# A fused block on eight cores: q's matrix placed before the Toeplitz blocks, taps, scans and a weight split reordered in the middle stage

## The chip, the cores and the metric

One Trainium2 chip, all eight cores. Each core works on one batch element of 1,024 tokens and 128 channels, with nothing shared between cores. The metric is the device time in microseconds of the slowest core.

## The reference, cut to what matters

Three residual stages follow one another: half a feed-forward network, a long-convolution mixer with its own gated network, and the same half feed-forward network again. The middle stage is what the change touches:

```python
z = rmsnorm(u) @ in_proj_w.T
z_pre = conv3(z) + short_b            # depthwise, 3 taps
x2, x1, v = split(z_pre, 3)
h = sum(residues * exp(log_poles * t))
xv = x1 * v
y = (causal_conv(xv, h) + xv * D_skip) * x2
y = y @ out_proj_w.T + u
zm = rmsnorm(y, post_norm_w)
mlp = gelu(zm @ l1_w.T) * (zm @ l2_w.T) @ l3_w.T
x = x + y + mlp
```

## The kernel before

All five engines run one hand-written list of instructions each, in order, and they are tied together by semaphores only. A wait in such a list holds everything behind it on the same engine. The 1,024 tokens go in four steps (NB) of 256.

The long convolution is done in chunks of 32 tokens (C = 32). Within a chunk the impulse response is a Toeplitz block, held for each channel in `t_mat`; four transfers (L314) gather these blocks from a small array in memory. Across chunks a state of 16 poles a channel is carried. "State products" (L503) form each chunk's contribution with `v_mat`; `scan` on VectorE (L1050, two groups) carries it along; the state is split into a high and a low 16-bit part (`state_split_hi` on ScalarE, `state_lo_part` on VectorE, L1056); and the "q products" (L528) add it to the output with `q_mat`. Eight transfers (L320) place the blocks of `q_mat` out of `q_pairs`, whose low half GpSimd computes (L1282, `q_ready`).

TensorE's order in this stage: projections with taps (L412, L413, L416) and x2's projection (L445 to L447) for the four steps, with the transposes of the next step's input between them (L334); the state products; the Toeplitz products (L514); a wait for `q_placed`; four products of ones (`keep_warm`, L452), whose result nobody reads; the q products, each group after `state_split` and `state_rest`; a wait for `mlp_w_ready`; four more products of ones; then the output projection (L540).

x2 takes its third tap on ScalarE (`last_tap`, L723, one for each half of the tokens) and its other two on VectorE (`add_taps`, L1042, 512 columns each). VectorE's order after the products of x1 and v (`gate_xv` L949, `transpose_xv` L955): `decay_c` (L1025), `ln_shift` (L1028), the low part of the last quarter of `xvT` (L1032), taps 1 and 0 of the first half, scan 0, tap 1 of the second half, scan 1, low part of state 0, tap 0 of the second half, low part of state 1. Then it turns y in pieces (`turn_y`, L1070), gates it with x2 (`gate_y`, L1077) and sums it.

GpSimd takes inverse roots (L1199, among them `mix_root(i)`, which the normalisation of step i needs), makes the low part of q, scales and splits the weights of the gated network (`l12_lo`, shown as l_lo, L1292, `mlp_w_ready`) and the low parts of `xvT` (L1227).

Of the kernel before, what the change touches and what calls it, by code (L numbers as in the profile page):

```python
# [7 lines left out]
ALU = mybir.AluOpType  # L8
# [3 lines left out]
P = 128  # L12
# [6 lines left out]
S = 16  # L19
# [7 lines left out]
NB = TILES // T4  # L27
C = 32
NC = L // C
NCB = BT // C  # L30
PIECES = NB - 1 + T4
QUADS = P // C
NM = C // 2
HALF = QUADS * S
# [23 lines left out]
def macaron_core(nc, x, w1t, w2t, smalls, pole_rows, residue_rows, mix_w, mlp_w, out):  # L58
    with ExitStack() as ctx:
# [227 lines left out]
        @block.sync  # L287
        def _(sp):
            half = TILES // 2
            sp.dma_start(xres[:, 0:T4, :], x[:, 0:T4, :]).then_inc(x_loaded[0], 16)  # L290
            sp.dma_start(sm[:, 0:B2_AT], smalls[:, 0:B2_AT]).then_inc(small_loaded, 16)
            sp.dma_start(w1s[:], w1t).then_inc(w1_loaded, 16)
            sp.dma_start(xres[:, T4:half, :], x[:, T4:half, :]).then_inc(x_loaded[1], 16)
            sp.dma_start(w2s[:], w2t).then_inc(w2_loaded, 16)
            sp.dma_start(res_rows[:], residue_rows).then_inc(residues_loaded, 16)
            sp.dma_start(xres[:, half:TILES, :], x[:, half:TILES, :]).then_inc(x_loaded[2], 16)
            sp.dma_start(sm[0:2, B2_AT:SMALL_COLS], smalls[0:2, B2_AT:SMALL_COLS]).then_inc(b2_loaded, 16)
            sp.dma_start(mixw[:], mix_w).then_inc(mix_loaded, 16)
            sp.dma_start(mlpw[:], mlp_w).then_inc(mlp_loaded, 16)


            sp.wait_ge(v_zeroed, 1)
            sp.wait_ge(v_ready, 1)
            for q in range(QUADS):
                rq = slice(q * C, (q + 1) * C)
                sp.dma_start(v_mat[rq, :, q * S:(q + 1) * S], v_all[rq]).then_inc(v_placed, 16)
            sp.wait_ge(impulse_ready, 1)
            sp.dma_start(impulse_dram[:, :], impulse[:]).then_inc(impulse_stored, 16)
            sp.wait_ge(t_zeroed, ZERO_PIECES)
            sp.wait_ge(impulse_stored, 16)  # L310
            for q in range(QUADS):
                rq = slice(q * C, (q + 1) * C)
                src = bass.AP(impulse_dram, q * C * HW, [[1, C], [HW, C], [1, C]])
                sp.dma_start(t_mat[rq, :, rq], src).then_inc(t_placed, 16)  # L314
            sp.wait_ge(q_zeroed, 1)
            sp.wait_ge(q_ready, 1)
            for h in range(2):
                for q in range(QUADS):
                    rq = slice(h * HALF + q * S, h * HALF + (q + 1) * S)
                    sp.dma_start(q_mat[rq, :, q * C:(q + 1) * C], q_pairs[rq]).then_inc(q_placed, 16)  # L320

            for i in range(NB):

                for tiles in out_pieces(i):
                    sp.wait_ge(resid_done, NB + i + 1 + tiles.start % T4)
                    sp.dma_start(out[:, tiles, :], xres[:, tiles, :]).then_inc(out_stored, 16)
            sp.wait_ge(out_stored, 16 * PIECES)

        @block.tensor
        def _(pe):  # L330
# [118 lines left out]
            def keep_warm(ps, products):  # L449

                for _ in range(products):
                    pe.matmul(ps, ones_h[:, 0:P], ones_h[:], start=True, stop=True)  # L452
# [63 lines left out]

            pe.wait_ge(q_placed, 16 * 2 * QUADS)
            pe.wait_ge(scanned, 2)
            keep_warm(ps_warm, 4)
            for g in range(2):  # L520
                pe.wait_ge(state_split, g + 1)
                pe.wait_ge(state_rest, g + 1)
# [28 lines left out]
            def gate_up(i, f):  # L551
                j = i * NG + f
                if f == 0:
                    pe.wait_ge(z_lo, i + T4)
                if j >= 3:
                    pe.wait_ge(glu_done, j - 2)
                elif j == 1:

                    pe.wait_ge(y_sum, 4)
                for part, m in enumerate((f, NG + f)):  # L560
                    o = ps_l12[j % 3][0:GP, part, :]
                    pe.matmul(o, l12_hi[:, m, :], zT_hi[:, i % 2, :], start=True, stop=False)  # L562
                    pe.matmul(o, l12_hi[:, m, :], zT_lo[:, i % 2, :], start=False, stop=False)  # L563
                    last = pe.matmul(o, l12_lo[:, m, :], zT_hi[:, i % 2, :], start=False, stop=True)  # L564
                last.then_inc(l12_mm, 1)
# [10 lines left out]
                        last = pe.matmul(o, gg[:, i, f, cut], l3[:, f, :], start=f == 0, stop=f == NG - 1)  # L576
                last.then_inc(l3_mm, 1)

            pe.wait_ge(mlp_w_ready, 1)
            keep_warm(ps_warm, 4)  # L580
            project_out(0)
            project_out(1)
# [36 lines left out]
        def _(act):  # L619
# [59 lines left out]
            def split_xvT(i):  # L679
                act.wait_ge(xvT_done, i + 1 if i < NB - 1 else PIECES)  # L680
                at = slice(i * NCB, (i + 1) * NCB)
                act.activation(xvT_hi[:, :, at], xvT[:, :, at], ACT.Copy).then_inc(xvT_split, 1)
# [36 lines left out]
            def last_tap(h):  # L719

                act.wait_ge(x2_stored, (h + 1) * NB // 2)
                first = h * L // 2
                act.activation(x2T[:, first:first + L // 2], x2_raw[:, K - 1 + first:K - 1 + first + L // 2],  # L723
                               ACT.Identity, bias=sbc[:, 0:1], scale=tap_x2[:, K - 1:K]).then_inc(x2_tap, 1)

            for i in range(1, NB):
                copy_v(i)
                if i + 1 < NB:
                    mix_split_hi(i + 1)
                store_x2(i - 1)  # L730
                if i == 1:
                    mix_norm(3)
                else:
                    split_xvT(i - 2)
            split_xvT(NB - 2)
            last_tap(0)
            split_xvT(NB - 1)
            store_x2(NB - 1)
            last_tap(1)
# [64 lines left out]
        def _(dve):  # L804
# [146 lines left out]
            def transpose_xv(p):  # L951

                at, _ = xv_piece(p)
                dve.wait_ge(xv_done, p + 1)
                dve.transpose(xvT[:, :, at.start // C:at.stop // C].rearrange("p c k -> p k c"),  # L955
                              xv[:, at].rearrange("p (k t) -> p k t", t=C)).then_inc(xvT_done, 1)
# [55 lines left out]
            gate_xv(1)  # L1012
            transpose_xv(0)
            transpose_xv(1)
            mix_split_lo(3)
            gate_xv(2)
            transpose_xv(2)

            for p in range(NB - 1, PIECES):
                gate_xv(p)  # L1020
            for p in range(NB - 1, PIECES):
                transpose_xv(p)

            dve.wait_ge(decay_exp, 1)
            dve.tensor_copy(decay_c[:, :, 1:NC], decay[:].unsqueeze(2).to_broadcast([P, NM, NC - 1]))\  # L1025
                .then_inc(decay_ready, 1)
            dve.wait_ge(ln_rstd, 1)
            dve.scalar_tensor_tensor(ln_shift[:], mv[:, MIX, :, 0], -1.0, r_ln[:], ALU.mult, ALU.mult)\  # L1028
                .then_inc(ln_shift_ready, 1)
            dve.wait_ge(xvT_split, NB)  # L1030
            last_at = slice((NB - 1) * NCB, NB * NCB)
            dve.tensor_tensor(xvT_lo[:, :, last_at], xvT[:, :, last_at], xvT_hi[:, :, last_at], ALU.subtract)\  # L1032
                .then_inc(xvT_rest, 1)

            def add_taps(h, *ks):
                first = h * L // 2
                for k in ks:
                    if k == 1:
                        dve.wait_ge(x2_tap, h + 1)
                    else:  # L1040
                        dve.wait_ge(x2_second, h + 1)
                    dve.scalar_tensor_tensor(x2T[:, first:first + L // 2], x2_raw[:, first + k:first + k + L // 2],  # L1042
                                             tap_x2[:, k:k + 1], x2T[:, first:first + L // 2], ALU.mult, ALU.add)\
                        .then_inc(x2_second if k == 1 else x2_done, 1)

            def scan(g):
                dve.wait_ge(state_mm, g + 1)
# [8 lines left out]
                dve.scalar_tensor_tensor(state_lo[:, at], state[:, at], 1.0 / STATE_SCALE, state_hi[:, at], ALU.mult,  # L1056
                                         ALU.subtract).then_inc(state_rest, 1)

            add_taps(0, 1, 0)
            scan(0)  # L1060
            add_taps(1, 1)
            scan(1)
            state_lo_part(0)
            add_taps(1, 0)
            state_lo_part(1)

            def turn_y(p):

# [120 lines left out]
        def _(pool):  # L1189
# [86 lines left out]
            mix_root(1)  # L1276
            link(pool.tensor_scalar(wx2_hi[:], wprime[:, 0:D], 1.0, 1.0, ALU.mult, ALU.mult))
            pool.tensor_tensor(wx2_lo[:], wprime[:, 0:D], wx2_hi[:], ALU.subtract).then_inc(wx2_ready, 1)
            mix_root(2)
            mix_root(3)  # L1280
            pool.wait_ge(q_hi, 1)
            pool.tensor_tensor(q_parts[:, :, :, 1], q_all[:, :, :], q_parts[:, :, :, 0], ALU.subtract).then_inc(q_ready, 1)  # L1282

            pool.wait_ge(mlp_loaded, 16)
            link(pool.tensor_scalar(l12s, l12s, postw, 1.0, ALU.mult, ALU.mult))
# [3 lines left out]
            pool.wait_ge(ln_var, NB)  # L1289
            inverse_root(r_ln, var_ln, slice(0, TILES)).then_inc(ln_rstd, 1)  # L1290
            split_xvT_lo(0)
            pool.tensor_tensor(l12_lo[:], l12, l12_hi[:], ALU.subtract).then_inc(mlp_w_ready, 1)  # L1292
            for i in range(1, NB - 1):
                split_xvT_lo(i)

            def z_root(i):
                pool.wait_ge(squared, i + 1)
# [81 lines left out]
```

## Time and profile before

| | us |
|---|---|
| median of three runs | 84.05 (83.7 to 84.55) |
| profiled execution, its own time | 84.24 |
| span of its slowest core (core 5) | 82.5 |
| spans of the eight cores | 79.2 to 82.5 |
| TensorE busy on core 5 | 70.0 (85%) |
| VectorE busy | 66.5 (81%) |
| ScalarE busy | 51.2 (62%) |
| GpSimd busy | 40.4 (49%) |

The time of an execution is 1.74 us more than the span of its slowest core. Times within a core count from that core's first instruction. SPq is the queue of SyncE, which issues the transfers; PEld is TensorE's loading of weights.

### The profile page before, as it was taken

Reading aid. Unit: us, or ns where it says so; the run is one execution under the profiler, and the core shown is the slowest. Engines: PE = TensorE matmul, PEld = TensorE weight load, DVE = VectorE, ACT = ScalarE, POOL = GpSimd, SP = SyncE. Lnnn points to the kernel's source line nnn. Section 1 sums busy time; section 2 is a strip of 40 time slices with the busy share of each in tenths; the row PEclk is TensorE's granted clock in tenths of the full one; section 3 lists DMA queues with packets and bytes.
Section 4 is the critical chain, followed back from the end, with each engine's and each line's share of the span. In section 5 each row is a group of like instructions: output and inputs, shape, how many; then the busy total and the mean of one; then the engine's idle time right before and its main releaser. Section 6 shows DMA issues by size and latency. Waiting matters only on the chain.

```text
span 82.5 us, 2103 instructions; the slowest of 8 cores (79.2 to 82.5 us)
## 1 busy us (share of the span) xinstructions
PE 70.0 (85%) x760; PEld 58.4 (71%) x760; DVE 66.5 (81%) x213; ACT 51.2 (62%) x133; POOL 40.4 (49%) x62
## 2 busy tenths in 40 slices
PE   3872995599999999999699867959989999999960
PEld 2402663289997999799598735759979999679840
DVE  4953999999579998666999398789798988997770
ACT  3816591967287999964969512745360699858700
POOL 6661069857075558979700003690620305976800
PEclk9999999999999999999999999999999999999999
DMA  1379975500000000188121000000000000002203
GB/s 15 84 160 316 375 275 77 62 4 16 0 0 8 0 0 4 19 136 138 31 50 24 0 8 4 0 0 0 0 12 0 0 0 0 0 0 68 68 18 109
DMA packets 12678, 4.29 MB, mean 52 GB/s; under 512 B 10998, under 2 KB 11896, under 8 KB 12668
## 3 DMA queue, kind: packets, MB, share of 16 engines
q1 hardware_dynamic: 12660, 4.15, 20.8%
q8 instruction: 6, 0.10, 0.6%
q10 hardware_dynamic: 8, 0.01, 0.2%
q14 instruction: 4, 0.03, 0.2%
HBM read 3.07 MB, written 0.56 MB: 44 GB/s over the span
## 4 chain that ended last, share of the span: by engine, by line
PE 52%; DVE 22%; issue 10%; POOL 9%; ACT 4%; POOLq 0%; DVEq 0%; ACTq 0%
PE bank L383 10%; PE bank L576 4%; PE bank L334 3%; POOL rstd L1199 3%; PE banks L514 3%; PE bank L412 3%; PE bank L413 3%; PE bank L416 3%; PE banks L355 3%; POOL r_z L1199 3%; DVE bn L819 3%; PE bank L503 2%; PE banks L356 2%; DVE quad_of L966 2%; DVE h_lo L868 2%
## 5 line engine op out<-in xcount | busy, mean ns | idle before, releaser
L1199 POOL TENSOR_TENSOR rstd<-var,mhalf 128x2 f32<-128x2 f32 x12 | 9.2, 763 | 21.7 <-DVE var L833 15.8
L383 PE MATMUL bank<-w_wide,h 128*128 128x128 f32 x64 | 11.9, 315 | 0.0
L651 ACT ACTIVATE h<-banks,small_in 128x256 f32<-128x256 f32 x20 | 8.3, 481 | 3.0 <-PE banks L356 3.0
L383 PEld LDWEIGHTS bank<-w_wide,h 128*128 128x128 f32 x64 | 9.7, 218 | 0.1
L1199 POOL TENSOR_TENSOR r_z<-z_ss,mhalf 128x2 f32<-128x2 f32 x4 | 2.9, 714 | 13.3 <-DVE sq L1091 8.7
L779 ACT ACTIVATE g<-bank 112x256 f32<-112x256 f32 x12 | 4.6, 384 | 6.2 <-PE bank L564 5.5
L842 DVE TENSOR_SCALAR xn<-xres,mv,rstd 128x128 f32<-128x128 f32 x16 | 7.2, 491 | 1.2 <-POOL rstd L1199 0.8
L355 PE MATMUL banks<-xnT_hi,w 128*128 128x256 f16 x24 | 7.1, 325 | 1.1 <-DVE xnT_lo L858 1.0
L452 PE MATMUL bank<-ones_h 128*128 128x256 f16 x29 | 6.3, 362 | 1.3 <-DVE ones_h L959 1.3
L356 PE MATMUL banks<-xnT_lo,w 128*128 128x256 f16 x24 | 7.1, 323 | 0.0
L562 PE MATMUL bank<-zT_hi,l_hi 128*112 128x256 f16 x24 | 6.6, 274 | 0.0
L563 PE MATMUL bank<-zT_lo,l_hi 128*112 128x256 f16 x24 | 6.5, 272 | 0.0
L564 PE MATMUL bank<-zT_hi,l_lo 128*112 128x256 f16 x24 | 6.5, 272 | 0.0
L576 PE MATMUL bank<-mlpw,gg 112*128 112x128 f32 x48 | 6.1, 277 | 0.3 <-DVE gg L1114 0.3
L372 PE MATMUL bank<-w,h_hi 128*128 128x128 f16 x32 | 6.0, 227 | 0.5 <-DVE h_lo L868 0.4
L868 DVE TENSOR_TENSOR h_lo<-h,h_hi 128x256 f16<-128x256 f32 x9 | 5.8, 647 | 0.4 <-ACT h_hi L654 0.3
L576 PEld LDWEIGHTS bank<-mlpw,gg 112*128 112x128 f32 x48 | 5.7, 192 | 0.6 <-DVE gg L1114 0.6
L373 PE MATMUL bank<-w,h_lo 128*128 128x128 f16 x32 | 5.9, 225 | 0.0
L819 DVE BATCH_NORM_STATS2 bn<-xres 128x6 f32<-128x128 f32 x24 | 5.7, 278 | 0.2
L412 PE MATMUL bank<-xinT_hi,wk_hi 128*128 128x256 f16 (+1 forms) x24 | 5.4, 266 | 0.0
L413 PE MATMUL bank<-xinT_hi,wk_lo 128*128 128x256 f16 (+1 forms) x24 | 5.4, 265 | 0.0
L1114 DVE TENSOR_TENSOR gg<-bank,g 112x256 f32<-112x256 f32 x12 | 4.9, 418 | 0.6 <-ACT g L779 0.4
(171 smaller groups left out, 219.8 us busy)
## 6 DMA issues: line engine op xcount, KB each, us to landing
mlpw<-mlp_w SPq DMA_DIRECT2D x1, 592.0 KB, 7.8
mixw<-mix_w SPq DMA_DIRECT2D x1, 576.0 KB, 6.6
t_mat<-impulse_dram SPq DMA_DIRECT2D x4, 128.0 KB, 3.7
out<-xres SPq DMA_DIRECT2D x3, 128.0 KB, 2.1
xres<-x SPq DMA_DIRECT2D x2, 128.0 KB, 4.0
w_raw<-w1t SPq DMA_DIRECT2D x1, 256.0 KB, 5.3
w_raw<-w2t SPq DMA_DIRECT2D x1, 256.0 KB, 5.0
res_rows<-residue_rows SPq DMA_DIRECT2D x1, 256.0 KB, 5.2
```

What stands on the lines that cost most here:

```text
L355: pe.matmul(o, w1[:, cut], xnT_hi[:, n % 2, :], start=True, stop=False)
L356: pe.matmul(o, w1[:, cut], xnT_lo[:, n % 2, :], start=False, stop=True).then_inc(up_done, 1)
L383: pe.matmul(o, h32[:, n % 2, f, cut], w2_wide[:, f - 1 if f else 0, :], start=False, stop=False)
L412: pe.matmul(o, wk_hi[:, k, wc], xinT_hi[:, at.start + k:at.stop + k], start=k == 0, stop=False)
L413: pe.matmul(o, wk_lo[:, k, wc], xinT_hi[:, at.start + k:at.stop + k], start=False, stop=False)
L562: pe.matmul(o, l12_hi[:, m, :], zT_hi[:, i % 2, :], start=True, stop=False)
L576: last = pe.matmul(o, gg[:, i, f, cut], l3[:, f, :], start=f == 0, stop=f == NG - 1)
L651: act.activation(h32[:, n % 2, f, :], ps, ACT.Gelu, bias=bias).then_inc(gelu_done, 1)
L819: last = dve.bn_stats(bn[:, which, t, :], xres[:, t, :])
L842: last = dve.tensor_scalar(dst[:, t, :], xres[:, tile, :], mv[:, which, tile, 0:1], rstd[:, which, tile:tile + 1], ALU.subtract, ALU.mult)
L868: dve.tensor_tensor(h_lo[:, n % 2, f, :], h32[:, n % 2, f, :], h_hi[:, n % 2, f, :], ALU.subtract)\
L1199: return pool.tensor_tensor(dst[:, at], src[:, at], mhalf[:, at], ALU.pow)
```

## The change

Five edits, all in the order of things; only the four products of ones are left out.

- On SyncE the eight transfers of `q_mat`, with their waits for `q_zeroed` and `q_ready`, stand ahead of the four of `t_mat`.
- GpSimd makes the low part of q ahead of `mix_root(2)` and `mix_root(3)`. `l12_lo` moves behind its parts of `xvT` and waits until both low parts of the state are done.
- TensorE loses the four products of ones ahead of the q products. `mlp_w_ready` is waited for ahead of the first `gate_up`; ahead of the output projection it waits for the load of those weights only.
- ScalarE runs `last_tap(0)` one step earlier.
- VectorE runs `decay_c` before the last two steps' work, tap 1 of x2's first half and `ln_shift` ahead of the last two products of x1 and v, tap 0 of the first half behind them, then both scans and both low parts of the state, and last both taps of the second half.

```diff
@@ sync
             sp.dma_start(impulse_dram[:, :], impulse[:]).then_inc(impulse_stored, 16)
+            sp.wait_ge(q_zeroed, 1)
+            sp.wait_ge(q_ready, 1)
+            for h in range(2):
+                for q in range(QUADS):
+                    rq = slice(h * HALF + q * S, h * HALF + (q + 1) * S)
+                    sp.dma_start(q_mat[rq, :, q * C:(q + 1) * C], q_pairs[rq]).then_inc(q_placed, 16)
             sp.wait_ge(t_zeroed, ZERO_PIECES)
             sp.wait_ge(impulse_stored, 16)
...
-            sp.wait_ge(q_zeroed, 1)
-            sp.wait_ge(q_ready, 1)
-            for h in range(2):
-                for q in range(QUADS):
...
@@ tensor
             pe.wait_ge(scanned, 2)
-            keep_warm(ps_warm, 4)
...
+                if j == 0:
+                    pe.wait_ge(mlp_w_ready, 1)
...
-            pe.wait_ge(mlp_w_ready, 1)
+            pe.wait_ge(mlp_loaded, 16)
             keep_warm(ps_warm, 4)
@@ scalar
+                if i == 2:
+                    last_tap(0)
             split_xvT(NB - 2)
-            last_tap(0)
@@ vector
             transpose_xv(1)
+            dve.wait_ge(decay_exp, 1)
+            dve.tensor_copy(decay_c[:, :, 1:NC], ...).then_inc(decay_ready, 1)
             mix_split_lo(3)
             gate_xv(2)
             transpose_xv(2)
...
+            add_taps(0, 1)
+            dve.wait_ge(ln_rstd, 1)
+            dve.scalar_tensor_tensor(ln_shift[:], ...).then_inc(ln_shift_ready, 1)
+            for p in range(NB - 1, PIECES):
+                gate_xv(p)
+            for p in range(NB - 1, PIECES):
+                transpose_xv(p)
+            add_taps(0, 0)
+            dve.wait_ge(xvT_split, NB)
...
-            add_taps(0, 1, 0)
             scan(0)
-            add_taps(1, 1)
             scan(1)
             state_lo_part(0)
-            add_taps(1, 0)
             state_lo_part(1)
+            add_taps(1, 1, 0)
@@ gpsimd
+            pool.wait_ge(q_hi, 1)
+            pool.tensor_tensor(q_parts[:, :, :, 1], ...).then_inc(q_ready, 1)
             mix_root(2)
             mix_root(3)
-            pool.wait_ge(q_hi, 1)
-            pool.tensor_tensor(q_parts[:, :, :, 1], ...).then_inc(q_ready, 1)
...
             split_xvT_lo(0)
-            pool.tensor_tensor(l12_lo[:], l12, l12_hi[:], ALU.subtract).then_inc(mlp_w_ready, 1)
             for i in range(1, NB - 1):
                 split_xvT_lo(i)
+            pool.wait_ge(state_rest, 2)
+            pool.tensor_tensor(l12_lo[:], l12, l12_hi[:], ALU.subtract).then_inc(mlp_w_ready, 1)
```

## Rows read from the trace of the kernel before

**Rows 1.** Spans and granted clock of two of the eight cores.

```profile
core 0: 82.3 us, clock 0.959
core 5: 82.5 us, clock 1.000
```

**Rows 2.** The page, part 4: shares of the chain that ended last.

```profile
PE 52%; DVE 22%; issue 10%; POOL 9%; ACT 4%; POOLq 0%; DVEq 0%; ACTq 0%
```

**Rows 3.** Timeline of core 0, TensorE then VectorE, behind the Toeplitz products.

```profile
44.56 0.61 PE L452 MATMUL bank<-ones_h 128*128 128x256 f16 x4 [1.31 <-DMA q_mat<-q_pairs]
...
46.51 0.51 DVE L1070 STREAM_TRANSPOSE yT<-banks 128x128 f32<-128x128 f32 x2 [2.22 <-PE banks L528]
```

**Rows 4.** Timeline of TensorE inside the q products: core 2, then core 5.

```profile
45.63 0.21 PE L528 MATMUL banks<-state_lo,q_mat 64*128 64x31 f16 x2 [1.55 <-issue]
...
46.58 0.19 PE L528 MATMUL banks<-state_lo,q_mat 64*128 64x31 f16 x2 [0.23 <-issue]
```

**Rows 5.** Windows of core 0 (PE, PEld, DVE, ACT, POOL, then clock) after the turn.

```profile
47.20:60.00 12.80, 12.13 (x80) 10.93 (x80) 10.68 (x32) 5.38 (x24) 5.46 (x8) 0.76 0.00 1
```

**Rows 6.** Timeline of core 5, TensorE.

```profile
30.26 0.38 PE L334 MATMUL bank<-ident,xin 128*128 128x128 f32 x2
...
40.26 2.06 PE L503 MATMUL bank<-xvT,v_mat 128*64 128x32 f32 x64 [0.74 <-DVE xvT L955]
42.25 0.19 PE L514 MATMUL banks<-xvT_hi,t_mat 128*128 128x32 f16 x1
...
44.68 0.60 PE L452 MATMUL bank<-ones_h 128*128 128x256 f16 x4
45.21 0.19 PE L528 MATMUL banks<-state_hi,q_mat 64*128 64x31 f16 x2
```

**Rows 7.** Timeline of core 5, VectorE.

```profile
19.69 1.10 DVE L842 TENSOR_SCALAR xn<-xres,mv,rstd 128x128 f32<-128x128 f32 x2
...
29.24 0.60 DVE L842 TENSOR_SCALAR xin<-xres,mv,rstd 128x128 f32<-128x128 f32 x2
...
32.18 1.03 DVE L937 SCALAR_TENSOR_TENSOR mix_shift<-mv,rstd 128x2 f32<-128x2 f32 x1
...
41.17 1.52 DVE L1042 SCALAR_TENSOR_TENSOR x2T<-x_raw,small_in,x2T 128x512 f32<-128x512 f32 x2
...
43.86 0.68 DVE L1050 TENSOR_TENSOR_SCAN state<-decay_c,bank 128x256 f32<-128x256 f32 x1
...
45.44 0.42 DVE L1056 SCALAR_TENSOR_TENSOR state_lo<-state,state_hi 128x256 f16<-128x256 f32 x1
47.21 0.51 DVE L1070 STREAM_TRANSPOSE yT<-banks 128x128 f32<-128x128 f32 x2 [1.35 <-PE banks L528]
```

**Rows 8.** Timeline of core 5, GpSimd.

```profile
19.64 0.82 POOL L1272 TENSOR_SCALAR wk_hi<-wk 128x768 f16<-128x768 f32 x1
...
28.66 0.43 POOL L1278 TENSOR_TENSOR wx_lo<-wprime,wx_hi 128x128 f16<-128x128 f32 x1
...
31.92 1.27 POOL L1282 TENSOR_TENSOR q_pairs<-q_all,q_pairs 128x512 f16<-128x512 f32 x1
...
37.73 1.47 POOL L1292 TENSOR_TENSOR l_lo<-mlpw,l_hi 128x672 f16<-128x672 f32 x1
```

**Rows 9.** Timeline of SyncE's queue on core 5.

```profile
33.24 2.64 SPq L314 DMA_DIRECT2D t_mat<-impulse_dram  x4
35.98 6.76 SPq L320 DMA_DIRECT2D q_mat<-q_pairs  x8
```

**Rows 10.** The tile t_mat, issue to landing: core 5, then core 0.

```profile
DMA to landing us min/median/max: 2.7/3.7/3.8
...
DMA to landing us min/median/max: 3.7/4.1/5.9
```

**Rows 11.** The tile q_mat on core 5: its issues, and issue to landing.

```profile
L320 SPq DMA_DIRECT2D q_mat<-q_pairs x8: 594/595/1617, 36.0 to 42.1; - x8
...
DMA to landing us min/median/max: 2.1/2.1/3.1
```

More of the change, by code:

```diff
@@ L314, in _ @@
                 sp.dma_start(t_mat[rq, :, rq], src).then_inc(t_placed, 16)
-            sp.wait_ge(q_zeroed, 1)
-            sp.wait_ge(q_ready, 1)
-            for h in range(2):
-                for q in range(QUADS):
-                    rq = slice(h * HALF + q * S, h * HALF + (q + 1) * S)
-                    sp.dma_start(q_mat[rq, :, q * C:(q + 1) * C], q_pairs[rq]).then_inc(q_placed, 16)
             for i in range(NB):
@@ L1014, in _ @@
             transpose_xv(1)
+            dve.wait_ge(decay_exp, 1)
+            dve.tensor_copy(decay_c[:, :, 1:NC], decay[:].unsqueeze(2).to_broadcast([P, NM, NC - 1]))\
+                .then_inc(decay_ready, 1)
             mix_split_lo(3)
@@ L1017, in _ @@
             transpose_xv(2)
[L1019 to L1033, printed above, removed]
             def add_taps(h, *ks):
@@ L1044, in add_taps @@
                         .then_inc(x2_second if k == 1 else x2_done, 1)
+            add_taps(0, 1)
+            dve.wait_ge(ln_rstd, 1)
+            dve.scalar_tensor_tensor(ln_shift[:], mv[:, MIX, :, 0], -1.0, r_ln[:], ALU.mult, ALU.mult)\
+                .then_inc(ln_shift_ready, 1)
+            for p in range(NB - 1, PIECES):
[4 more added lines that the diff above has]
+            dve.wait_ge(xvT_split, NB)
+            last_at = slice((NB - 1) * NCB, NB * NCB)
+            dve.tensor_tensor(xvT_lo[:, :, last_at], xvT[:, :, last_at], xvT_hi[:, :, last_at], ALU.subtract)\
+                .then_inc(xvT_rest, 1)
             def scan(g):
@@ L1278, in _ @@
             pool.tensor_tensor(wx2_lo[:], wprime[:, 0:D], wx2_hi[:], ALU.subtract).then_inc(wx2_ready, 1)
+            pool.wait_ge(q_hi, 1)
+            pool.tensor_tensor(q_parts[:, :, :, 1], q_all[:, :, :], q_parts[:, :, :, 0], ALU.subtract).then_inc(q_ready, 1)
             mix_root(2)
             mix_root(3)
-            pool.wait_ge(q_hi, 1)
-            pool.tensor_tensor(q_parts[:, :, :, 1], q_all[:, :, :], q_parts[:, :, :, 0], ALU.subtract).then_inc(q_ready, 1)
             pool.wait_ge(mlp_loaded, 16)
```

## The prediction, made before the changed kernel was run

> **What bounds the kernel now.** I read the spans of the cores first. The slowest has 82.5 us at full clock; core 0 has 82.3 at a mean clock of 0.959 [rows 1]. The time is a maximum over unlike cores, so one core's chain is not enough. The chain of waits gives TensorE 52% and VectorE 22% of core 5's span [rows 2]: a relay between the two. Then I read the middle stage on the timelines, where the cores differ.
>
> On core 0 TensorE stands still for 1.31 us behind the Toeplitz products until q's matrix has landed; only then come the ones and the q products, and VectorE waits 2.22 us for them [rows 3]. Core 7 shows the same. On core 5 the ones begin at 44.68 without a wait, and VectorE waits 1.35 us [rows 6, 7]. On core 2 the q products break off for 1.55 us inside their second group, put down to "issue"; core 5 has 0.23 us at that same instruction [rows 4]. The cores that stood still then run for some us at half clock: core 0 has a mean of 0.76 from 47.2 to 60 us, between the levels 1.2 and 2.4 GHz [rows 5]. Core 5 has neither stall nor low clock. It is slowest because it comes to this stage later; the same turn of y is at 46.51 on core 0 and at 47.21 on core 5 [rows 3, 7].
>
> So there are two kinds of slowest core: one that waits for q and loses clock, and one that is late from the loads at the start. The change helps the first kind more.
>
> **The sum on core 5, in its own times.**
>
> Earlier low part of q, on GpSimd. The step behind `wx2_lo` now is q's low part, from 29.09 (28.66 + 0.43) for 1.27 us, to 30.36 [rows 8]. `mix_root(2)` waits behind it, and so do others. VectorE begins the pair of `xin` normalisations at 29.24 [rows 7], 0.15 us after it. The rows show what happens to such a pair beside a GpSimd operation on whole tiles: `xn`, the same form, took 1.10 us from 19.69 where it takes 0.60 elsewhere, and ended 0.33 us after GpSimd's 19.64 + 0.82 = 20.46 [rows 7, 8]. Where q's low part stands now, a shift of two columns took 1.03 us and ended at 33.21, as q's did at 33.19 [rows 7, 8]. So the pair ends at 30.36 + 0.33 = 30.69 in place of 29.84. TensorE wants it for the transposes at 30.26 [rows 6], so everything there moves by about 0.47 us with the handover. From there to the state products TensorE is nearly without idle time, so I keep it: **+0.45**. Lower bound 0 (GpSimd loses the race on every core), upper 0.9 (the second of the pair is caught behind `mix_root(2)` as well, a further 0.4).
>
> VectorE ahead of the state products. `decay_c` goes into a wait. Tap 1 of the first half (1.52 / 2 = 0.76 us [rows 7]) goes into VectorE's wait for the last v; `ln_shift` follows it and delays the first of two products of x1 and v, while the second waits for TensorE anyway. I take 0; if the cover is gone, 0.1 to 0.3. Tap 0 of the first half and the last low part of `xvT` are due when the Toeplitz products start, 2.0 us after the state products [rows 6]; both fit in 1.2 us.
>
> Scans. The scan of group 1 starts at 43.86, though its products end about 42.3, because a tap stands before it [rows 6, 7]. Now it starts with its products, some 1.5 us earlier. ScalarE's norm of two tiles between the two splits takes back about 0.3, so the last low part of the state, which ended at 45.86, ends near 44.2. That is before the Toeplitz products end (44.68), so it ends no wait any more: about 0.2 us between the two groups of q products goes. The ones go too: 45.21 - 44.68 = 0.53 [rows 6]. Together 0.73. But the break of 0.23 us [rows 4] comes at the same instruction on four of the eight cores, and on neither core that waited for q before; TensorE now arrives there 0.73 earlier. If the end of the break is fixed, the gain is 0; if its length is, 0.73; if it goes, 0.96. I take **0.5**, an estimate between these.
>
> `l12_lo` against the taps. GpSimd starts `l12_lo` (1.47 us [rows 8]) as the last low part of the state ends, when VectorE starts its last two taps (0.76 each). VectorE's tap is first, GpSimd gets in at the handover, the second tap waits. The taps end 0.76 + 1.4 + 0.7 = 2.85 us after 44.2, at 47.05, and the turn of y, 47.21 before, can start at 47.0 at the earliest, though TensorE would let it at 46.7. This takes back 0.3 of the 0.5: **-0.2** is left. The rows show this blocking for a pair of one-input operations and for a tiny one with two inputs, not for a tap of 512 columns; without it the turn gains the full 0.5. The Trainium skill, page "SBUF — State Buffer", section "SBUF: two separate sides", says that VectorE and GpSimd share one pair of ports under an exclusive lock, and that a VectorE operation with two inputs in SBUF needs it. By that rule the taps are blocked whole, as I have taken them; without it the sum would be 0.3 lower.
>
> The transfers. q's eight issues take 0.595 us and a gap each, 5.2 us in all [rows 11], from 30.36: t's begin at 35.6 in place of 33.24. From the first issue of t to its last landing are 2.64 - 0.64 + 3.8 = 5.8 us [rows 9, 10], so t lands at 41.4. The Toeplitz products want it at 42.25 + 0.45 = 42.7. Hidden, with 1.3 us to spare; q has landed long before. The wait for the split weights moves to `gate_up`, which comes after 50 us, and they are done by 46.5: nothing.
>
> Core 5: +0.45 - 0.2 = **+0.25**, a span of 82.75.
>
> **Core 0.** It has the same +0.25 and loses the excess of its wait, 2.22 - 1.35 = 0.87 us [rows 3, 7]. From the turn of y to the end it took 82.3 - 46.51 = 35.8 us against core 5's 82.5 - 47.21 = 35.3, so the low clock cost it 0.5. If it does not come back, 82.3 + 0.25 - 0.87 - 0.5 = 81.2.
>
> **The execution.** A repeat with core 5 late would take 82.75 + 1.74 = 84.5, beside 84.24; one without a late core about 81.2 to 82 + 1.74 = 82.9 to 83.7. The profiled time is 0.19 above the median, so not every execution has so late a core. The likeliest case lies between: **83.8 us**.
>
> **Rivals.**
> (a) Faster, 83.0. The cores that stood still set most executions, and the gain on them reaches the median: -0.87 - 0.5 + 0.25 = -1.1. For it: four of eight cores show a stall or a low clock. Against it: the slowest one shows neither. If GpSimd's earlier q delays nothing as well, 82.6.
> (b) Slower, 85.0. t's blocks come late. On core 0 a landing of t took up to 5.9 us, median 4.1 [rows 10], and q's issues in their present place take 6.76 us [rows 9]. With 6.76 and 2.0 + 5.9 = 7.9 t lands at 45.0 in core 5's times, 2.3 us after it is wanted; with half of that excess, 1 us late. The point from which it decides is 1.3 us of slack. For it: the wait would only have moved from q to t. Against it: q's long issue (1617 ns, the others 595 [rows 11]) stands behind t's full queue, which is gone.
> (c) The low part of q gains nothing and the locks cost more than taken: both at their upper ends give 84.05 + 0.7 = 84.75, still within 1%.
>
> **How the numbers follow.** My forecast, with (c) in it, has 0.50; (a) 0.34; (b) 0.16. About 1% (0.84 us) is what a measurement of this kernel tells from no change. Forecast and (c) lie within it. The range goes from (a)'s lower time, 82.6, to 84.9, just short of (b)'s. Faster by over 1% 0.34, within 1% 0.49, slower 0.17.
>
> **What would show it.** In the profile after: the first pair of `xin` behind q's low part ends near 30.7 and TensorE has an idle time of 0.4 us or more ahead of its transposes (no idle: the first term is wrong). No core waits for q or t behind the state and Toeplitz products (a wait for t: rival b). The break among the q products is shorter than 0.5 us on all cores. `l12_lo` stands between the last two taps, and the turn of y starts behind the second. The clock stays high after 47 us on every core. The prediction would be wrong if the early loads make no core late in most executions, or if t's gather waits behind q's.

## The result: slower by half a per cent to one per cent

The changed kernel took 84.62 us in the median of 20 runs (83.97 to 85.91), the kernel before 84.03 (82.94 to 85.83) beside it: ratio 1.0102, 95% interval [1.0073, 1.0131]. On another chip it was 1.0048 [0.9994, 1.0101]. Medians here are of all executions; ratios and their intervals leave out those in which one die ran slower than the other or the time was over 1.5% above the kernel's fastest. The forecast of 83.8 had the wrong sign.

To compare cores, I cut each core's trace at three events that both kernels have: the start of GpSimd's `wx2_lo` (the tile `wx_lo`), the first state product, and the first turn of y. On core 7 of the changed kernel, the slowest of its profiled execution (84.58 us), they stand at 28.87, 41.11 and 47.62 us of a span of 82.8. The stretches between them are 12.24, 6.51 and 35.18 us.

| stretch, us | before, mean of 8 cores | after, mean of 8 cores |
|---|---|---|
| `wx2_lo` to state products | 11.45 (11.42 to 11.60) | 12.23 (12.22 to 12.24) |
| state products to turn of y | 7.32 (6.59 to 8.30) | 6.56 (6.50 to 6.78) |
| turn of y to the end | 35.66 | 35.62 |

The first row is a loss that every core pays: 0.78 us in the mean, 0.77 to 0.81 on seven cores and 0.63 on core 5. The second is a gain of 0.76 in the mean, but unevenly spread: 1.8 us on core 2, which had the longest break, nothing on core 4 (0.05) or core 6.

In these two traces loss and gain cancel, and the profiled executions differ by 0.34 us only (84.24 and 84.58). Other executions show that the gain is usually smaller. Of the 38 executions of the kernel before that the ratios of the later runs count, 5 had a mean span of the eight cores as long as the traced one's (81.4 us); the mean of all 38 is 81.0. The changed kernel has 81.46 in the mean of its 15, and on the chip of g1 81.58 beside 80.96. The traced cores reached `wx2_lo` no later than those of the changed kernel (27.0 and 27.1 us in the mean). So this execution of the kernel before probably stood still more than most do, and where there is less to gain, the loss is left.

The lines of core 7 that answer to [rows 6 to 9] follow, in their order. First GpSimd (start, duration, engine, line, tiles, count; in brackets the idle time and what ended it):

```profile
28.87 0.43 POOL L1281 TENSOR_TENSOR wx_lo<-wprime,wx_hi 128x128 f16<-128x128 f32 x1
29.26 1.27 POOL L1283 TENSOR_TENSOR q_pairs<-q_all,q_pairs 128x512 f16<-128x512 f32 x1
30.63 0.81 POOL L1202 TENSOR_TENSOR rstd<-var,mhalf 128x2 f32<-128x2 f32 x1
...
45.23 1.92 POOL L1298 TENSOR_TENSOR l_lo<-mlpw,l_hi 128x672 f16<-128x672 f32 x1 [3.19 <-DVE state_lo L1061]
```

VectorE:

```profile
29.30 1.25 DVE L831 TENSOR_SCALAR var<-mv 128x2 f32<-128x2 f32 x1
30.47 0.15 DVE L833 TENSOR_SCALAR var_ln<-mv 128x2 f32<-128x2 f32 x1
30.54 0.59 DVE L844 TENSOR_SCALAR xin<-xres,mv,rstd 128x128 f32<-128x128 f32 x2
...
42.27 0.69 DVE L1055 TENSOR_TENSOR_SCAN state<-decay_c,bank 128x256 f32<-128x256 f32 x1
43.20 0.69 DVE L1055 TENSOR_TENSOR_SCAN state<-decay_c,bank 128x256 f32<-128x256 f32 x1 [0.25 <-PE bank L503]
...
44.72 0.43 DVE L1061 SCALAR_TENSOR_TENSOR state_lo<-state,state_hi 128x256 f16<-128x256 f32 x1 [0.51 <-ACT state_hi L753]
45.06 2.63 DVE L1031 SCALAR_TENSOR_TENSOR x2T<-x_raw,small_in,x2T 128x512 f32<-128x512 f32 x2
47.62 0.50 DVE L1073 STREAM_TRANSPOSE yT<-banks 128x128 f32<-128x128 f32 x2
```

TensorE, and SyncE's queue:

```profile
31.18 0.44 PE L334 MATMUL bank<-ident,xin 128*128 128x128 f32 x2 [0.55 <-DVE xin L844]
...
41.11 2.06 PE L503 MATMUL bank<-xvT,v_mat 128*64 128x32 f32 x64 [0.73 <-DVE xvT L957]
...
46.79 0.19 PE L527 MATMUL banks<-state_hi,q_mat 64*128 64x31 f16 x2 [0.21 <-issue]
...
30.61 5.22 SPq L314 DMA_DIRECT2D q_mat<-q_pairs  x8
35.93 3.33 SPq L320 DMA_DIRECT2D t_mat<-impulse_dram  x4
```

Three things stand there. VectorE's `var`, two columns wide and 0.17 us long elsewhere, took 1.25 us and ended as q's low part did (below I call it a lock when an operation of one engine is held until one of the other ends); the `xin` pair came wholly behind it, and TensorE stood still for 0.55 us (0.69 to 0.71 on the other seven cores). The last two taps took 2.63 us instead of 1.52 [rows 7] around `l12_lo`, and the turn of y starts directly behind them, without the wait for TensorE that it had [rows 3, 7]. No core waits for q. After the turn core 0 now runs at full clock, where it had 0.76 [rows 5]; the columns are as there:

```profile
47.20:60.00 12.80, 10.67 (x83) 9.35 (x84) 11.14 (x35) 5.72 (x25) 5.42 (x8) 1.00 0.01 1
```

### The profile page after: what moved, and what is told of

It reads as the page before. It is cut to its first block, busy times and chain, and to the rows that moved or that the text cites. A ratio compares the mean times of both kernels' runs of the same rounds, so it can differ in the third digit from the quotient of the medians.

```text
span 82.8 us, 2096 instructions; the slowest of 8 cores (80.5 to 82.8 us)
## 1 busy us (share of the span) xinstructions
PE 69.5 (84%) x756; PEld 58.1 (70%) x756; DVE 67.8 (82%) x213; ACT 51.2 (62%) x133; POOL 41.5 (50%) x62
## 4 chain that ended last, share of the span: by engine, by line
PE 35%; DVE 33%; issue 10%; ACT 9%; POOL 9%; POOLq 0%; DVEq 0%; ACTq 0%
PE bank L383 4%; DVE h_lo L870 4%; DVE bn L821 4%; PE bank L577 4%; PE bank L334 3%; POOL rstd L1202 3%; DVE x2T L1031 3%; PE banks L355 3%; POOL r_z L1202 3%; PE bank L412 3%; PE bank L416 3%; PE bank L413 3%; DVE quad_of L968 2%; DVE xn L844 2%; PE banks L356 2%
## 5 line engine op out<-in xcount | busy, mean ns | idle before, releaser
L452 PE MATMUL bank<-ones_h 128*128 128x256 f16 x25 | 5.7, 377 | 1.3 <-DVE ones_h L961 1.3
```

## The experiments

Each ratio is against the kernel before on the same chip. Four chips were used: e1, e2, e3, e5 (before: 84.86 us); e4, e6, e7, e8 (84.79); the f runs (84.54); the g runs (84.35). The columns A and B are the first two stretches of the table above, mean of eight cores. A, B and the counts are of one traced execution of each kernel, the ratio is of many: a wait that comes in some executions only can stand in the one and hardly in the other. "t" counts cores that stood still ahead of the Toeplitz products by 0.4 us or more, "q" those that waited for q's matrix by 1 us or more, "break" the cores with a break among the q products, with its lengths.

| kernel | A | B | t | q | break | ratio |
|---|---|---|---|---|---|---|
| before | 11.45 | 7.32 | 0 | 2 | 4, 0.17 to 1.55 | 1 |
| after | 12.23 | 6.56 | 0 | 0 | 8, 0.19 to 0.71 | 1.0102 [1.0073, 1.0131] |
| g1, after again | 12.23 | 6.92 | 3 | 0 | 8, 0.21 to 0.74 | 1.0048 [0.9994, 1.0101] |
| e1, after, q's low part early | 11.43 | 6.57 | 0 | 0 | 7, 0.24 to 0.78 | 0.9928 [0.9870, 0.9986] |
| e2, after, `l12_lo` at its old place | 13.47 | 6.41 | 0 | 0 | 6, 0.35 to 0.62 | 1.0199 [1.0119, 1.0278] |
| e3, both | 12.69 | 6.68 | 0 | 0 | 7, 0.26 to 0.81 | 1.0110 [1.0027, 1.0193] |
| e4, before, q's low part where the change has it | 12.25 | 6.85 | 0 | 1 | 1, 0.16 | 1.0013 [0.9966, 1.0060] |
| e5, before, q's low part early and q's transfers first | 11.49 | 6.74 | 0 | 0 | 3, to 0.22 | 0.9949 [0.9891, 1.0006] |
| e6, before without the ones | 11.43 | 6.82 | 0 | 0 | 2, 0.39, 0.41 | 0.9964 [0.9911, 1.0017] |
| e7, e1 with `l12_lo` beside the scans | 11.49 | 6.42 | 0 | 0 | 6, 0.26 to 0.76 | 0.9866 [0.9809, 0.9923] |
| e8, e7 with the ones | 11.49 | 6.40 | 0 | 0 | 0 | 0.9808 [0.9752, 0.9864] |
| f4, e8 again | 11.51 | 6.47 | 0 | 0 | 0 | 0.9913 [0.9872, 0.9954] |
| f1, after with the ones | 12.24 | 7.48 | 6 | 0 | 1, 0.33 | 1.0012 [0.9963, 1.0062] |
| g3, f1 again | 12.23 | 7.28 | 6 | 0 | 2, 0.27, 0.37 | 1.0122 [1.0070, 1.0175] |
| f2, after, `l12_lo` beside the scans | 12.23 | 6.56 | 1 | 0 | 7, 0.15 to 0.62 | 1.0042 [0.9990, 1.0094] |
| f3, before, VectorE's new order alone | 11.46 | 7.02 | 0 | 2 | 3, 0.21 to 0.65 | 1.0010 [0.9952, 1.0068] |
| g2, after, t's transfers first | 12.23 | 6.65 | 0 | 0 | 7, 0.21 to 0.76 | 1.0196 [1.0115, 1.0277] |

**Where the 0.78 us come from: e1, e4, e5.** e1 takes q's low part from between `wx2_lo` and `mix_root(2)` and puts it behind `wk_hi`, some 7 us earlier. e4 does the reverse, one part of the change in the kernel before. e5 is the kernel before with the early place and the new order of transfers.

```
             link(pool.tensor_scalar(wk_hi[:], wk[:], 1.0, 1.0, ALU.mult, ALU.mult))
+            pool.wait_ge(q_hi, 1)
+            pool.tensor_tensor(q_parts[:, :, :, 1], ...).then_inc(q_ready, 1)
...
-            pool.wait_ge(q_hi, 1)
-            pool.tensor_tensor(q_parts[:, :, :, 1], ...).then_inc(q_ready, 1)
             mix_root(2)
```

> The changed kernel with one move: q's low part on GpSimd straight behind the high part of the taps' weights, where GpSimd waits 2.7 us and VectorE has hardly any work with two inputs in SBUF. Theory (the lock): q's low part held up VectorE's step before the second normalisation, and TensorE waited 0.70 us for it on seven of eight cores; this gives the whole 0.79 us between wx2_lo and the state products back (12.23 to 11.45 us), and the time falls by 0.8 to 83.8 us. Rival (the loss comes with q's transfers ahead of t's, or with the reordered taps, and the wait on TensorE was only a sign of it): the stretch shortens but the time stays within 0.2 of the changed kernel's, 84.4 to 84.8 us.

> The kernel before with only this: q's low part on GpSimd ahead of the third and fourth inverse root, as in the change; the transfers stay in their old order. Theory (the lock upstream is the whole loss): the stretch from wx2_lo to the state products grows from 11.45 to 12.2 us on every core, and the time by 0.8 us, ratio 1.009. Rival (half of it is absorbed by waits further on): 11.8 us and a ratio of 1.004.

> The kernel before with only this: q's low part in GpSimd's free place, and q's transfers ahead of t's. Theory (the slowest core of an execution is one that is late from the loads, and the stalls for q fall on others): no core waits for q any more, the mean from the state products to the turn falls from 7.32 to about 6.8 us, but the time falls by 0.3 us at most, 83.7 to 84.0. Rival (as I predicted: stalls for q and the half clock behind them set many executions): 83.2 us.

Stretch A is 11.43 in e1, 12.25 in e4, on all cores: the loss belongs to that one instruction's place. These are the VectorE rows of core 7 in e1 that answer to `var` and `xin` above; GpSimd's `wx2_lo` ran from 27.07 for 0.43 us:

```profile
27.49 0.17 DVE L831 TENSOR_SCALAR var<-mv 128x2 f32<-128x2 f32 x1
27.57 0.16 DVE L833 TENSOR_SCALAR var_ln<-mv 128x2 f32<-128x2 f32 x1
27.64 0.59 DVE L844 TENSOR_SCALAR xin<-xres,mv,rstd 128x128 f32<-128x128 f32 x2
```

e1's ratio need not be the lock alone: its q transfers also leave the queue sooner, and t lands 1.1 us or more ahead of its products on all cores.

e4 missed its expected loss in time. A grew by 0.8, but q's low part was made sooner, only one core of the trace waited for q, and B was 6.85 in place of 7.32. That these two together make the unchanged ratio fits one trace of each kernel, and is not shown beyond it. Core 4, the one that waited:

```profile
44.44 0.66 PE L452 MATMUL bank<-ones_h 128*128 128x256 f16 x4 [1.39 <-DMA q_mat<-q_pairs]
```

**Why `l12_lo` had to move: e2, e3.**

```
             split_xvT_lo(0)
+            pool.tensor_tensor(l12_lo[:], l12, l12_hi[:], ALU.subtract).then_inc(mlp_w_ready, 1)
             for i in range(1, NB - 1):
                 split_xvT_lo(i)
-            pool.wait_ge(state_rest, 2)
-            pool.tensor_tensor(l12_lo[:], l12, l12_hi[:], ALU.subtract).then_inc(mlp_w_ready, 1)
```

> The changed kernel with one move: the low part of the gated network's weights back between GpSimd's first and second part of xvT, with no wait for the state. Theory (the second lock): the last two taps take 1.5 us again in place of 2.63, the turn of y waits for TensorE only, and the stretch from the state products to the turn falls from 6.56 to about 6.3; time 84.3 us. Rival (the break among the q products ends last anyway, and moves to the same place): 6.5 us and 84.6 us.

> Both moves in one kernel. Theory: both locks are gone, 11.45 us to the state products and 6.3 us from there to the turn; time 83.5 us, below both kernels (ratio to the kernel before 0.994). Rival (late cores from the loads set the time, and what is left behind the turn takes back what the middle gives): 84.0 us, no difference from before.

Both missed. I expected the last taps to come free at no cost; instead the same lock appeared earlier. Core 4 of e3, VectorE, GpSimd, TensorE:

```profile
36.55 1.85 DVE L1031 SCALAR_TENSOR_TENSOR x2T<-x_raw,small_in,x2T 128x512 f32<-128x512 f32 x1
38.33 0.62 DVE L1037 SCALAR_TENSOR_TENSOR ln_shift<-mv,r_ln 128x8 f32<-128x8 f32 x1
...
36.38 1.47 POOL L1295 TENSOR_TENSOR l_lo<-mlpw,l_hi 128x672 f16<-128x672 f32 x1
38.00 1.55 POOL L1230 TENSOR_TENSOR xvT_lo<-xvT,xvT_hi 128x256 f16<-128x256 f32 x2
...
40.13 2.06 PE L503 MATMUL bank<-xvT,v_mat 128*64 128x32 f32 x64 [1.96 <-DVE xvT L957]
```

The tap that was moved forward takes 1.85 us beside `l12_lo`, 0.67 us in the changed kernel; TensorE waits 1.96 us where it waited 0.73. The two moves belong together.

**Where `l12_lo` costs nothing: e7, f2.**

```
-            pool.wait_ge(state_rest, 2)
+            pool.wait_ge(xvT_rest, NB)
             pool.tensor_tensor(l12_lo[:], l12, l12_hi[:], ALU.subtract).then_inc(mlp_w_ready, 1)
```

> The changed kernel with q's low part in GpSimd's free place (as in e1_q_early) and the low part of the gated network's weights started when the last part of xvT is done, so that it runs beside the two scans, which read one input from SBUF and one from PSUM. Theory (the lock needs two inputs in SBUF): the scans keep their 0.69 us each, the last two taps take 1.5 us in place of 2.62, the stretch to the turn falls from 6.57 to 6.4 us, now ended by TensorE and its breaks; the time is 83.6 us, 0.2 below e1_q_early. Rival (a scan is blocked too): a scan takes up to 1.5 us more and the stretch grows to 7 us or more, 84.3.

> The changed kernel with the low part of l12 released by the last low part of xvT, so that GpSimd makes it beside the scans and not between VectorE's last two taps. Theory 'the taps are held by l12's low part for 1.1 us, but TensorE's q products end only shortly ahead of the turn': the pair of taps takes 1.5 us in place of 2.6, the turn of y then waits for TensorE 0.5 to 1.3 us, the stretch from state products to turn falls by 0.1 to 0.2 us from 6.56, and the ratio against the kernel before is about 1.008 (e7, the same with q's low part early, had 0.9866 beside e1's 0.9928, intervals overlapping). Rival 'the lock on the taps is the larger part of the loss': stretch down by 0.6 or more, ratio 1.002 or less. Rival 'the scans are held in its place': scans of over 0.9 us where they take 0.69, no gain.

`l12_lo` then runs beside the scans. The rows are of core 7 of e8, which has this edit too, GpSimd's first:

```profile
39.64 1.47 POOL L1299 TENSOR_TENSOR l_lo<-mlpw,l_hi 128x672 f16<-128x672 f32 x1 [0.36 <-DVE xvT_lo L1049]
...
39.51 0.69 DVE L1056 TENSOR_TENSOR_SCAN state<-decay_c,bank 128x256 f32<-128x256 f32 x1
40.45 0.69 DVE L1056 TENSOR_TENSOR_SCAN state<-decay_c,bank 128x256 f32<-128x256 f32 x1 [0.25 <-PE bank L503]
...
42.31 1.53 DVE L1032 SCALAR_TENSOR_TENSOR x2T<-x_raw,small_in,x2T 128x512 f32<-128x512 f32 x2
44.80 0.51 DVE L1074 STREAM_TRANSPOSE yT<-banks 128x128 f32<-128x128 f32 x2 [0.96 <-PE banks L528]
```

The scans keep their 0.69 us, the taps their 1.53, and 1.0 us of slack appears ahead of the turn. So of the 1.1 us that the taps lost, only some 0.15 was on the path (B 6.57 in e1, 6.42 in e7). In f2 the mean of B did not fall (6.56, as in the changed kernel): three of its cores waited for t, by 0.16 to 0.68 us. The ratios of f2 and g1, and of e7 and e1, overlap.

**The ones and the break: e6, e8.**

```
             pe.wait_ge(scanned, 2)
+            keep_warm(ps_warm, 4)
```

> The kernel before without the four products of ones ahead of the q products. Theory (these products only filled a time in which TensorE would have waited anyway, for the last low part of the state or for its instructions): the mean from the state products to the turn stays at 7.0 to 7.3 us; ratio 0.998 to 1.002. Rival (they stood on the path): 0.53 us less on each core, ratio 0.994.

> e7_split_by_scans with the four products of ones put back ahead of the q products. Theory (what ends last is the arrival of TensorE's instructions, at a fixed distance behind the Toeplitz products): the breaks of 0.3 to 0.8 us go, and the stretch to the turn stays within 0.15 us of that without ones; no difference in time. Rival (the break is of fixed length): the stretch grows by 0.53 us and the time with it.

With the ones left out of the kernel before, TensorE waits elsewhere: 0.19 and 0.23 us for the two low parts of the state. B is 6.82, below the 7.0 to 7.3 expected, but no core of this trace waited for q, which has nothing to do with the ones. The break is tied to an instruction, not to data: in the trace it always begins 62 q products in where the four ones are kept (before, f3) and 66 in where they are left out (after, e7, g1), which is the same count from the last Toeplitz product. Four ones of 0.13 us each bring TensorE there 0.5 us later; with q and t landed early and VectorE in its new order, e8 and f4 have no break on 16 cores. In e5, with q early and the old order, three cores have one of up to 0.22, and in f3, where q lands late, three of up to 0.65.

The traces also name what ends the break. Among the DMA queues is one of the kind "instruction", q8, and it moves one packet of 16,384 bytes behind the first Toeplitz product. These are its lines from 41.5 to 45.0 us (packets, MB, share of 16 engines' time): core 2 of the kernel before, with a break of 1.55 us, then core 6 of the changed one, with 0.71.

```profile
q8 instruction: 1, 0.02, 4.5%
...
q8 instruction: 1, 0.02, 2.5%
```

The share times 16 engines times 3.5 us gives packets of 2.5 and 1.4 us. On core 2 the packet starts at 41.66 and ends at 44.15, and TensorE goes on at 45.63; on core 6 it ends at 43.19, and TensorE goes on at 44.64. In all 85 breaks of the 19 traces TensorE goes on 1.23 to 1.59 us behind the end of this packet, and on no core is that instruction started sooner behind it. So the break is a wait for instructions, as far as order in time can show it; no run changed the packet by itself.

**Is it VectorE's order or q's? f3.** (e8's VectorE and `l12_lo`, with q's low part and the transfers as before.)

> The kernel before with VectorE's new order alone (taps of the first half forward, scans behind their products, last taps at the end) and l12's low part behind the scans; q's low part and its transfers at their old places, the ones kept. Theory 'the cores are uneven in the kernel before because of the wait for q, and only the move of q takes it away': cores still stand still for q, 0.3 to 2.2 us behind the ones or ahead of the q products, since TensorE now wants q up to 0.7 us sooner; the stretch from state products to turn is uneven over the cores (6.4 on some, over 7.5 on others), the mean 7.0 to 7.3, ratio 0.993 to 1.000. Rival 'the order of VectorE is what gives the 0.76 us, and the move of q nothing': stretch about 6.4 to 6.6 on all cores, ratio about 0.981 as in e8.

Two cores wait 1.28 and 1.59 us for q and B is 7.02; the ratio is that of no change. e5, with q moved and VectorE as before, has no wait for q, B 6.74 and a ratio of 0.9949. In B neither half does what both do (6.40 in e8, 6.47 in f4); in time e5's interval overlaps f4's.

**The transfers of t: f1, g1, g3.** f1 and g3 are the changed kernel with the ones back.

> The changed kernel with its four products of ones put back, nothing else. Before it, e8 (with q's low part early, the split of l12 behind the scans and the ones kept) had taken from the first state product to the turn of y 6.40 us on every core with no break among the q products, e7 without the ones 6.42 in the mean with breaks of up to 0.76. Theory 'a break comes at a fixed distance behind the Toeplitz products, and four products of ones fill it': here the breaks at issue (0.19 to 0.71 us in the changed kernel) go from all eight cores, the stretch from state products to turn, 6.56 in the changed kernel, changes by no more than 0.1, as the taps set its end and not TensorE, and the time against the kernel before stays within 0.4% of the changed kernel's 1.010. Rival 'the ones are extra work on the path': 0.53 us more in that stretch, ratio about 1.016. Second rival 'the ones also keep the products behind them faster': ratio 1.004 or less.

> The changed kernel itself, once more. On its first chip it had 1.0102 against a kernel before of 84.03 us; on three other chips the kernel before took 84.5 to 84.9. With the ones kept (f1) t's last block landed 42.7 us in the times of core 7, where TensorE wanted it at 40.9: a last issue that took up to 3.3 us, and landings of up to 6.6. Theory 'the changed kernel has 0.8 us in its fixed loss ahead of the state products and now and then a late t, whatever the chip': stretch to the state products 12.23 on all cores, ratio 1.000 to 1.012; t's last landing 0 to 1.5 us ahead of the Toeplitz products on most cores, behind it on some in this or another run. Rival 'the loss is a matter of the first chip': ratio below 0.997.

> The changed kernel with the four products of ones, once more on another chip. In f1 six of eight cores waited 0.45 to 1.89 us ahead of the Toeplitz products until t's last block had landed. If that belongs to this order of transfers as a matter of chance, it is here on 0 to 3 cores, the stretch from state products to turn is 6.5 to 6.9 in the mean, and the ratio stands within 0.003 of the changed kernel's on the same chip. If the ones themselves bring it about (through where the instructions of TensorE are loaded), five or more cores show it again.

f1 missed: the breaks among the q products went on seven cores, but six stood still ahead of the Toeplitz products. Its ratio is no worse for that, and g3's, with the same waits, is 1.0122; one trace does not tell how often they come. Core 7 of f1, TensorE, the issues of t's four blocks (min, median, max in ns, first and last start), and issue to landing:

```profile
42.77 0.18 PE L514 MATMUL banks<-xvT_hi,t_mat 128*128 128x32 f16 x1 [1.89 <-issue]
...
L320 SPq DMA_DIRECT2D t_mat<-impulse_dram x4: 527/578/3262, 34.3 to 36.1; - x4
...
DMA to landing us min/median/max: 4.1/4.9/6.6
```

The profile names no releaser, but the last issue at 36.1 plus the longest landing of 6.6 is 42.7, the start of the products. It is the wait for t. The changed kernel itself shows it too in its second profile, g1; core 2:

```profile
42.35 0.18 PE L514 MATMUL banks<-xvT_hi,t_mat 128*128 128x32 f16 x1 [1.21 <-issue]
...
L320 SPq DMA_DIRECT2D t_mat<-impulse_dram x4: 547/582/3022, 34.4 to 36.2; - x4
...
DMA to landing us min/median/max: 3.8/4.7/6.0
```

36.2 + 6.0 = 42.2. In the first profile of the changed kernel the last landing is 0.3 to 1.2 us ahead of the products: no core waited, with little to spare. In e1, e7, e8 and f4 q's last issue starts 3.6 to 6.0 us before t's first (30.5 to 33.3), and none of 32 cores waits.

The traces show that the lateness begins among q's issues. About 4 us behind the start of `wx2_lo` a second instruction queue, q14, moves a packet of 8,192 bytes. Its lines in 3.5 us of g1, core 4, which waited, and core 6, which did not:

```profile
q14 instruction: 1, 0.01, 2.5%
...
q14 instruction: 1, 0.01, 0.8%
```

That is 1.4 and 0.45 us. On all 16 cores of after, g1, f1, g3 and f2 that are counted under "t" this packet took 1.03 to 1.68 us, q's fifth issue took 1.06 to 1.54, and the sixth came 0.2 us behind the packet's end; t's last issue then took 2.4 to 3.3. On 20 of the 24 other cores the packet took 0.3 to 0.84. Why it is slow on some cores, why t's last issue is long behind it, and why both came on 12 of 16 cores with the ones (f1, g3) and on 4 of 24 without (after, g1, f2), stays open.

**The order of the two loops: g2.**

> The changed kernel with the two loops of transfers in their old order, t's four blocks ahead of q's eight, the rest as changed. t's blocks are then issued from the time they have in the kernel before (about 5 us sooner than in the changed one) and q's from about 2.5 us behind. Theory 'q has slack when its low part is made early, whatever the order, and the order of the two loops costs t's slack': t lands 4 us or more ahead of the Toeplitz products, q some 1 us ahead of its products or up to 1 us behind them; no loss at t; the 0.8 us ahead of the state products stays; ratio 1.000 to 1.008. Rival 'the order of the loops is what frees the q products': waits for q of 1 us or more on two or more cores, as in the kernel before, ratio 1.012 or more.

t is then safe and q is not. The first trace showed no wait, so the ratio of 1.020 stood unexplained. Two more traces of the same kernel, h1 and h2 (executions of 84.95 and 84.83 us), were taken for that.

> The kernel of g2 (changed kernel, t's transfers ahead of q's), one more look. Its ratio of 1.020 is larger than its trace explains: no core waited for t or q there, and the stretch from state products to turn was 6.65 us. In that trace q's last issue stood at 41.0 on core 7 with landings of up to 2.9, so 43.9 against an end of the Toeplitz products near 44.6. Theory 'in other executions q lands late': at least two cores wait 0.3 to 1.5 us for q ahead of the q products in this or the second look. Rival: none does, and the loss of g2 stays unexplained.

Core 3 of h1 and core 6 of h2 waited 1.21 and 1.16 us for q; I had expected two in one of them, and got one in each. In h1 two more cores had breaks of 1.25 and 1.53. TensorE, core 3:

```profile
45.47 0.19 PE L527 MATMUL banks<-state_hi,q_mat 64*128 64x31 f16 x2 [1.21 <-DMA q_mat<-q_pairs]
```

That gives the direction, not the whole size of 1.020.

## Why the prediction was wrong

**The first term was too small.** It said that the `xin` pair would end 0.33 us behind q's low part, "+0.45". It ended 0.6 behind it, and the stretch to the state products grew by 0.63 us on a core like core 5 and by 0.8 on the others. In the taken row the pair was the first thing that VectorE started beside GpSimd, 0.05 us behind it, so its first half was held and only its second half came after [rows 7, 8]. Here the `var` of the next tiles stood ahead of the pair and was itself held for 1.25 us, so the whole pair came after. The upper bound of 0.9 was the nearer end. Rival (c) had this term larger, and its time, 84.75, is close to the measured 84.62; that is partly luck, as its other half, no gain from q, is not what the cores show.

**"Hidden, with 1.3 us to spare" failed.** The slack of t, taken from core 5 alone, where no landing took over 3.8 us [rows 10], was 0.3 to 1.2 us in the changed kernel's own trace, and on 3 of 8 cores of g1 it was negative by 0.74 to 1.21. This is rival (b), in its form "the wait would only have moved from q to t": it had a chance of 0.16, and its condition, a last landing near 6 us on a core like core 0 [rows 10], is what g1 and f1 show. The argument set against it, that q's long issue behind t's full queue would be gone, held for q and reappeared for t: the last issue of the second loop is now t's, with up to 3.0 us in g1 where q's had 1.6 [rows 11].

**The gain on the stalled cores came, and was used up.** The wait for q went from every core, the clock behind the turn stayed at full, B fell by 0.76 in the mean and in the first trace no longer differs between cores. Core 0 was forecast at 81.2 and has 81.8, of which 0.47 is that it reached `wx2_lo` later (27.74 against 27.27). But this only offset the first term, which all cores pay. e5 shows what the gain is worth without the loss: 0.9949 [0.9891, 1.0006]; e1, with the rest of the change, 0.9928.

**The sum on core 5 came out right by luck.** Core 7 of the changed kernel is late from the loads as core 5 was before. Against core 5 it has +0.63 in the first stretch and -0.43 in the second, together +0.20 where +0.25 was forecast (+0.45 and -0.2): two terms too small, with opposite signs.

**The step from cores to executions failed.** The forecast of 83.8 lies below the time with a late core because executions without one were to take 82.9 to 83.7. None of the 20 took less than 83.97. In every one of the 19 traces some core reached `wx2_lo` at 27.3 us or later, and the cores that neither waited nor were late (1, 4 and 6), which the sum left out, pay the whole 0.8 us and had 0.35 or less to gain in the second stretch.

**What held.** The scans start with their products and keep 0.69 us; `l12_lo` gets in between the two last taps, which take 2.63 us where 2.85 was worked out, and the turn starts behind them. The Trainium skill, page "GPSIMD Engine Reference", section "8. Key points", says that GpSimd contends with VectorE instructions that have two inputs in SBUF or run in a two-port mode; the taps (two inputs, 2.63 us instead of 1.52) and the scans (one of their inputs in PSUM, 0.69 us beside `l12_lo`) agree with it. `var` has one input, so by that rule it must have been in the two-port mode; no run here tells that.

**The break was half right.** It was to stay under 0.5 us; it had 0.19 to 0.71, on all eight cores in place of four. Neither its end nor its length was fixed, as the forecast had weighed: it ends when the packet of instructions has landed. The ones left out gave nothing where they were (e8 against e7: 0.9808 and 0.9866, intervals overlapping; B 6.40 and 6.42).

The best version found is e8: the change with q's low part behind `wk_hi`, `l12_lo` beside the scans and the ones kept. It took 82.93 us against 84.79 (0.9808 [0.9752, 0.9864]), and on another chip, as f4, 83.58 against 84.54 (0.9913 [0.9872, 0.9954]). f4 was expected at 0.981 within 0.005 if the gain was real in that size; it missed, and the two intervals do not overlap. A gain of about 1% is what both show.

## What to carry to other kernels

Moving a GpSimd step that uses whole tiles earlier moves its lock on VectorE with it: look at every VectorE instruction that starts in its new window, the two-column ones too, and choose a window in which TensorE is not waiting for them (here 7 us earlier; from `wk_hi` to `wx2_lo` the cores took 7.7 to 9.0 us with it and without it). When two loops of small transfers share one queue, changing their order moves the wait to the last one; make the data early so that neither is last. Judge slack by the slowest landing over all cores and more than one execution, and judge a stall's worth by what all cores pay for its removal. A single trace can show more waiting than most executions have: compare its spans with those of the others first.

## What the runs showed of the hardware

- A VectorE operation on 128x2 elements took 1.25 us instead of 0.17 on all eight cores, where it started 0.04 us behind a GpSimd operation on 128x512 elements; with that operation 7 us earlier (e1) it took 0.17 again.
- The scans and a GpSimd operation of 1.47 us ran side by side with neither longer.
- TensorE broke off at one fixed instruction, 66 matmuls behind the last Toeplitz product, for 0.15 to 1.55 us, put down to "issue", and went on 1.23 to 1.59 us behind the end of a 16,384-byte packet of the instruction queue q8 (85 breaks); the packet took 0.9 to 2.5 us.
- The longest of t's four issues took 0.6 to 3.3 us where most take 0.6, and a block landed up to 6.6 us after its issue; with q's eight issues just ahead this reached TensorE on 16 of 40 cores, with the last of them 3.6 to 6.0 us ahead on none of 32.
